# One chunk of 28 of the first two edge sums, read row by row on ScalarE's queue

## The chip, the cores and the metric

The kernel runs on one core of one Trainium2 chip. The metric is the device time of one execution in microseconds; three runs of the kernel before gave 5639.41 to 5645.19 us, median 5642.52. The core has five engines that each run a program of their own: TensorE (PE in the profile), VectorE (DVE), ScalarE (ACT), GpSimd (POOL) and SyncE (SP), which synchronise through semaphores. ScalarE and SyncE issue plain DMAs from their own instruction streams; GpSimd issues indirect DMAs, whose row numbers it reads from memory.

## What is computed

A graph of 6250 nodes with 256 features and 100,000 edges (`src`, `dst`, `edge_weight`) goes through four layers, each added to its input. What matters here is the first, two steps of a graph network:

```python
neigh = x[col]                                          # one row of 256 floats per edge
agg = jax.ops.segment_sum(neigh, row, num_segments=n)   # summed by the edge's other node
deg = jnp.maximum(segment_sum(ones, row), 1.0)[:, None]
h = (x + agg / deg) @ W.T + b                           # then a row norm, and silu
```

Both steps use the same `row` and `col`. A mixture of experts follows, then a third, weighted sum over the edges, and a feed-forward layer over half of the rows.

## The kernel before

The first stage sorts the edges by target node, so that the edges of one tile of 128 nodes lie together. After it, the source row numbers stand in `p.edge_row`, 128 partitions x 784 columns; a column is a *chunk* of 128 edges. The function `sum_over_edges` (line 730) is used three times, as `sum0`, `sum1` (both unweighted) and `sum2` (weighted).

In such a sum GpSimd issues one indirect DMA per chunk (line 888): it reads 128 rows of 1 KB from a table in DRAM (`xn` or `h1`) into one slot of the ring `got`, one row per partition. The ring has `SU` = 28 slots in `GROUPS` = 4 groups of `EU` = 7 chunks, so 784 chunks are 28 turns of the ring. From the fifth group on GpSimd waits on `s_free` before a group, until the group that used the slots before has been summed.

SyncE keeps the books (lines 817 to 835). In each turn it goes through the four groups in order: it waits on `s_sum` until the group two places back has been used, counts `s_free` up, then waits on `s_got[h]` until all seven gathers of the group have landed and counts `s_landed` up (`gate`, lines 104 to 108). All this stands in one program, so a wait for one group delays every later announcement and every later release.

TensorE multiplies, for each of 832 pieces (a chunk or a part of one that belongs to one tile of nodes), a 128 x 128 matrix of ones and zeros by the slot of the chunk (line 956). It reads the slot numbers and the number of landed groups that it needs from a plan that VectorE makes at the start of `sum0` (`plans`), by loads of sixteen and four registers (lines 944 and 947), and waits on `s_landed`. VectorE builds the matrices (line 1075) and adds the sums into `p.acc` (line 1118). ScalarE has no part in the two unweighted sums but for the start of `sum0`: it copies two transposed tables and clears `p.acc` (line 847), the last part of it after VectorE has finished the plan. Between the sums stand the dense stages (`gnn_dense`), where GpSimd issues scatters for the third sum's table. The stages follow one another with a barrier between them.

Other lines that the rows name: 235 (ScalarE's four loads of weights at the start), 267 (the last row of an input, 432 numbers to one partition), 299 (SyncE's loads of small parameters, issued one after the other), 1395 (in `gnn_dense`: loads of 128 rows at an address that depends on the loop's register), 1656 and 1678 (expert numbers loaded to a register; weights of an expert loaded only if it is another one than before, `cond=new`), 823 (SyncE's load of four numbers per turn).

Of the kernel before, what the change touches and what calls it, by code (L numbers as in the profile page):

```python
# [15 lines left out]
ALU = mybir.AluOpType  # L16
ACT = mybir.ActivationFunctionType
AX = mybir.AxisListType.X
F32 = mybir.dt.float32
# [3 lines left out]
I32 = mybir.dt.int32  # L23

P = 128
N = 6250
D = 256
# [3 lines left out]
NT = -(-N // P)  # L31
# [5 lines left out]
EU = 7  # L37
GROUPS = 4
SU = GROUPS * EU
HALF, QUARTERS = 4, 4  # L40
CH = EC
PLAN = HALF * QUARTERS
PIECES = -(-(E // P + NT) // (2 * PLAN)) * 2 * PLAN
QW = CH
BLOCK = 112
BLOCKS = CH // BLOCK
SE = 7
FLYING = 7

# [54 lines left out]
def gate(eng, sem, value, passed):  # L104


    eng.wait_ge(sem, value)
    eng.sem_inc(passed, 1)  # L108
# [618 lines left out]
    return eng.snap(register, min_val=1, max_val=most)  # L727


def sum_over_edges(p, source, order, weighted, table, own=None):  # L730

    nc, v = p.nc, p.nc.vector
    with ExitStack() as ctx:
        cols = D if weighted else D + 1
        fields = 2 if weighted else 1
        got = p.sb("got", [P, SU, cols], F32, ctx)
        onehot = p.sb("onehot", [P, QUARTERS * HALF, P], F32, ctx)
        spare = p.sb("spare", [P, 4], F32, ctx)  # L740

# [7 lines left out]
        s = lambda name: p.sem(name, ctx)  # L749
        s_got = [s(f"s_got{h}") for h in range(GROUPS)]  # L750

        s_added = [s(f"s_added{j}") for j in range(HALF)]
        s_ready, s_built, s_onehot, s_sum = s("s_ready"), s("s_built"), s("s_onehot"), s("s_sum")
        s_landed, s_free = s("s_landed"), s("s_free")
        if own is not None:
            own_rhs, own_biases = own
            own_row, own_flip = p.sb("own_row", [P, 2, D], F32, ctx), p.sb("own_flip", [P, 2, D], F32, ctx)
            own_bias = p.rec1[0:1, 0:D // 2, :].rearrange("a c f -> a (c f)").bitcast(F32)
            ps_flip = [p.ps(f"own_ps_flip{q}", [P, 512], ctx) for q in range(2)]
            ps_own = [p.ps(f"own_ps{q}", [P, 512], ctx) for q in range(2)]  # L760
            banks = banks + ps_flip + ps_own
            s_put, s_flip, s_copied, s_own, s_taken, s_kept = (
                s("own_" + x) for x in ("s_put", "s_flip", "s_copied", "s_own", "s_taken", "s_kept"))

        plan = p.plan[0:1, 0:PIECES // PLAN * (PLAN + QUARTERS)].rearrange("a (g v) -> a g v", v=PLAN + QUARTERS)
        freed = p.plan[0:1, PIECES // PLAN * (PLAN + QUARTERS):]
        if table is not None:
# [20 lines left out]
            row_i = room[0:1, at:at + PIECES].bitcast(I32)  # L788
# [27 lines left out]
        @block.sync  # L816
        def _(sp):
            if table is not None:
                sp.dma_start(raw, table.rearrange("(p q) a -> p q a", p=P)).then_inc(s_raw, 16)
                sp.wait_ge(s_plan, 3)  # L820

            def step(i):
                _, used = nc.values_load_multi_w_load_instructions(
                    freed[:, bass.ds(GROUPS * i, GROUPS)], (mybir.EngineType.SP,), min_val=0, max_val=PIECES // HALF,
                    skip_runtime_bounds_check_because="the table counts groups of four pieces, from one up")
                for h in range(GROUPS):
                    if not (isinstance(i, int) and h < 2):

                        sp.wait_ge(s_sum, at_least_one(sp, used[h], PIECES // HALF))
                        sp.sem_inc(s_free, 1)  # L830
                    gate(sp, s_got[h], 16 * EU * i + 16 * EU, s_landed)

            step(0)
            with sp.Fori(1, CH // SU) as i:
                step(i)

        @block.scalar
        def _(act):
            if table is not None:
                for k in range(fields):  # L840
                    act.wait_ge(s_turned, k + 1)
                    for a, n, bank in ((0, 512, 6), (512, BLOCKS * P - 512, 7)):
                        nc.scalar.activation(dense_flip[k][:, a:a + n], banks[bank][0:BLOCK, 0:n],
                                             ACT.Copy).then_inc(s_kept_flip, 1)

                def clear(a, b):
                    nc.scalar.activation(room[:, a:b], p.eps[:].to_broadcast([P, b - a]), ACT.Copy,
                                         scale=0.0).then_inc(s_zeroed, 1)

                clear(0, early)  # L850
                clear(at, NT * (D + 1))
                act.wait_ge(s_placed, 1)
                clear(early, at)

            def step(i, owns):
                for h in range(GROUPS):
                    q = h // 2
                    if h % 2 == 0 and q < owns:

                        nc.scalar.activation(own_row[:, q, :], flat(p.xb[:, bass.ds(2 * i + q, 1), :]),  # L860
                                             ACT.Copy).then_inc(s_put, 1)

                    if q < owns:
                        if h % 2 == 0:
                            act.wait_ge(s_flip, 2 * i + q + 1)
                            nc.scalar.activation(own_flip[:, q, :], ps_flip[q][:, 0:D], ACT.Copy).then_inc(s_copied, 1)
                        else:

                            gate(act, s_own, 2 * i + q + 1, s_taken)
                            nc.scalar.activation(flat(p.xb[:, bass.ds(2 * i + q, 1), :]), ps_own[q][:, 0:D],  # L870
                                                 ACT.Copy).then_inc(s_kept, 1)

            if own is not None:
                over_steps(act, step)
                act.wait_ge(s_kept, NT)

        @block.gpsimd
        def _(pool):
            if not weighted:
                pool.wait_ge(s_ready, 1)  # L880
            if table is not None:
                pool.wait_ge(s_table, 1)

            for g in range(CH // EU):
                if g >= GROUPS:
                    pool.wait_ge(s_free, g - GROUPS + 1)
                for c in range(EU * g, EU * (g + 1)):
                    pool.indirect_dma_start(got[:, c % SU, 0:D], None, source,  # L888
                                            bass.IndirectOffsetOnAxis(ap=p.edge_row[:, c:c + 1], axis=0)
                                            ).then_inc(s_got[g % GROUPS], 16)  # L890

        @block.tensor
        def _(pe):

            if table is not None:
# [14 lines left out]
                for half, (a, b) in enumerate(parts):  # L910
                    last = nc.tensor.matmul(banks[4 + half][:, 0:b - a], counts, ended[:, a:b], start=True, stop=True)
# [11 lines left out]
                for b in range(BLOCKS):  # L923
                    first, end = BLOCK * b, BLOCK * b + reach[b]
# [15 lines left out]
            def step(i, owns):  # L940
                for k in range(PER):
                    if k % QUARTERS == 0:
                        turn = flat(plan[:, bass.ds(2 * i + k // QUARTERS, 1), :])
                        _, where = nc.values_load_multi_w_load_instructions(
                            turn[:, 0:PLAN], (mybir.EngineType.PE,), min_val=0, max_val=SU - 1,
                            skip_runtime_bounds_check_because="the plan holds remainders by SU")
                        _, need = nc.values_load_multi_w_load_instructions(
                            turn[:, PLAN:], (mybir.EngineType.PE,), min_val=0, max_val=CH // EU,
                            skip_runtime_bounds_check_because="the plan counts groups of EU chunks, from one up")
# [32 lines left out]
        def _(dve):  # L982
# [53 lines left out]
            def plans(c):  # L1036
# [8 lines left out]
                                       in1=numbers.rearrange("a (g v) -> a g v", v=PLAN), op0=ALU.mult,  # L1045
                                       op1=ALU.add).then_inc(s_plan, 1)
                dve.wait_ge(s_plan, 2)
                last = numbers.rearrange("a (g q j) -> a g q j", q=QUARTERS, j=HALF)[:, :, :, HALF - 1]
                quarter = row_i[:, 0:PIECES // HALF].rearrange("a (g q) -> a g q", q=QUARTERS)
                c.link(v.tensor_scalar(quarter, last, 9363.0, None, ALU.mult))  # L1050
# [36 lines left out]
            if table is not None:  # L1087
                c = Chain(dve, s_dve)
# [1106 lines left out]

def build(nc, io, out):
    dram = {name: nc.dram_tensor(name, shape, dt).ap() for name, shape, dt in (
        ("table0", (P * QW, 1), I32), ("table1", (P * QW, 2), I32), ("xn", (NT * P, D), F32),
        ("h1", (NT * P, D), F32), ("x2", (NT * P, D), F32),
        ("moe_in", (MOE_TILES * FT, D), F32), ("moe_out", (MOE_TILES * FT + P, D), F32),  # L2200
        ("pair", (NT * P, 2 * D), F32))}
    with ExitStack() as ctx:
# [37 lines left out]
            source = io[name].rearrange("d a -> (d a)") if name == "L1_ffn_wr" else io[name]  # L2240
            p.small.append((row[:], source.partition_broadcast(P)))

        def stage(name, make, *args):

            p.stage = name + "_"
            with nc.cleanup_on_exit():  # L2246
                make(p, *args)

        stage("sort", sort_edges_and_normalize, io, dram)

        stage("sum0", sum_over_edges, dram["xn"], 0, False, dram["table0"])
        stage("gnn0", gnn_dense, 0, True, row_params["L0_gnn_b0"], row_params["L0_gnn_g0"],
              row_params["L0_gnn_beta0"], ACT.Silu, None, dram["h1"], (0, EC // 8))
        stage("sum1", sum_over_edges, dram["h1"], 0, False, None)
        stage("gnn1", gnn_dense, 1, True, row_params["L0_gnn_b1"], row_params["L0_gnn_g1"],
              row_params["L0_gnn_beta1"], ACT.Silu, io["x"], None, (EC // 8, EC // 4))

# [29 lines left out]
```

## Time and profile before

| | |
|---|---|
| median of three runs | 5642.52 us |
| the profiled execution, its own time | 5653.6 us |
| its span, first to last instruction | 5651.7 us |
| GpSimd busy | 3755.6 us (66%) |
| TensorE busy | 3509.4 us (62%), at a mean granted clock of 0.79 |
| VectorE busy | 2818.6 us (50%) |
| ScalarE busy | 831.1 us (15%) |
| moved by DMA | 497.38 MB, 88 GB/s |

Times in the profile count from the span's start. An engine's busy time leaves out the instructions of its sequencer: register operations, branches, semaphores, and the issue of DMAs on SyncE and ScalarE. Those are found under the engine's name with a q (SPq, ACTq) in the views of a single line and in the timeline. GpSimd's indirect DMAs do count as busy. A wait is put down to the instruction that ended it; "issue" is time in which the engine waited for nothing that the profile shows.

### The profile page before, as it was taken

To read this page: it belongs to the slowest core of one execution; us is meant where nothing else is said; L and a number is where in the kernel's file an instruction comes from. 1 tells how busy PE (TensorE), PEld (TensorE's weight loads), DVE (VectorE), ACT (ScalarE), POOL (GpSimd) and SP (SyncE) were. 2 spreads that over 40 slices of the span, in tenths; PEclk is the share of its full clock that TensorE was granted. 3 is DMA by queue.
4 is the path that set the end of the run, shared out by engine and by line. 5 is a ranking of instruction groups with operands and counts; after the bars stand their busy time and mean duration, and the time that the engine had idled before them with its cause. 6 is when DMAs were issued, how large, how long until landed. Compare 5 with 4: busy or idle time off the path is not lost. (4 is left out here: it accounts for less than half of the span.)

```text
span 5651.7 us, 63577 instructions
## 1 busy us (share of the span) xinstructions
PE 3509.4 (62%) x13693; PEld 2653.7 (47%) x13694; DVE 2818.6 (50%) x6837; ACT 831.1 (15%) x2066; POOL 3755.6 (66%) x3797
## 2 busy tenths in 40 slices
PE   6596455655562556655731699999146666656059
PEld 2254344444451444444531588888134444445047
DVE  9985444444465444444682011111465665556941
ACT  0296000000011000000141122222110000001412
POOL 3777677777767777777645777774567777774121
PEclk8798677777786777777855899999677887888579
DMA  4210233333313333333211322322433333332520
GB/s 175 51 15 0 73 102 103 104 102 103 104 42 98 103 103 103 103 102 103 59 46 69 110 68 64 97 64 64 149 117 100 99 100 99 100 99 59 165 86 18
DMA packets 290129, 497.38 MB, mean 88 GB/s; under 512 B 99253, under 2 KB 182880, under 8 KB 290048
## 3 DMA queue, kind: packets, MB, share of 16 engines
q0 software_dynamic: 163264, 345.19, 21.7%
q1 hardware_dynamic: 125696, 150.28, 8.3%
q10 hardware_dynamic: 1088, 1.05, 0.1%
q8 instruction: 25, 0.41, 0.0%
q14 instruction: 56, 0.46, 0.0%
HBM read 487.50 MB, written 92.89 MB: 103 GB/s over the span
## 5 line engine op out<-in xcount | busy, mean ns | idle before, releaser
L956 PE MATMUL sum_sums<-sum_got,sum_onehot 128*128 x4992 | 1705.4, 511 | 1315.8 <-SPq L108 947.3
L956 PEld LDWEIGHTS sum_sums<-sum_got,sum_onehot 128*128 128x128 f32 x4992 | 1265.9, 262 | 1734.6 <-issue 1481.5
L888 POOL DMA_INDIRECT sum_got<-xn,edge_row x1568 | 1557.1, 993 | 511.5 <-issue 476.7
L1118 DVE TENSOR_TENSOR acc<-acc,sum_sums 128x257 f32 (+1 forms) x2496 | 1053.8, 422 | 1423.9 <-PE sum_sums L956 1075.8
L1256 POOL DMA_INDIRECT table<-rec,addr x784 | 776.0, 990 | 278.9 <-issue 253.2
L888 POOL DMA_INDIRECT sum_got<-h,edge_row x784 | 759.6, 969 | 249.6 <-issue 238.5
L1256 POOL DMA_INDIRECT table<-sort_rec,sort_addr x392 | 393.0, 1003 | 198.5 <-issue 119.1
L1075 DVE TENSOR_TENSOR sum_onehot<-iota,edge_local 128x512 f32<-128x512 f32 x636 | 436.0, 686 | 21.5 <-PEq L2246 21.5
L1763 PE MATMUL moe_f_ps_y<-xb,moe_f_hT 128*128 128x256 f32 x1792 | 428.7, 382 | 0.0
L1747 PE MATMUL moe_f_ps_h<-moe_f_xT,xb 128*128 128x256 f32 x1792 | 424.0, 380 | 0.0
L1828 DVE TENSOR_TENSOR moe_f_y<-moe_f_ps_y,moe_b 128x256 f32<-128x256 f32 x112 | 42.4, 420 | 704.9 <-PE moe_f_ps_y L1763 704.9
L1763 PEld LDWEIGHTS moe_f_ps_y<-xb,moe_f_hT 128*128 128x128 f32 x1792 | 336.0, 190 | 56.0 <-issue 12.7
L1747 PEld LDWEIGHTS moe_f_ps_h<-moe_f_xT,xb 128*128 128x128 f32 x1792 | 337.1, 191 | 43.7
L1222 ACT ACTIVATE gnn_pr_spare<-eps 128x1 f32<-128x1 f32 x9 | 1.2, 192 | 2092.8 <-PEq L2246 2092.8
L310 PE MATMUL sort_placed<-acc 128*128 128x392 f16 x1576 | 264.5, 331 | 39.6 <-DVE acc L528 37.3
L1795 ACT ACTIVATE moe_f_hT<-moe_f_ps_h,moe_b 128x256 f32<-128x256 f32 x448 | 187.6, 470 | 627.9 <-PE moe_f_ps_h L1747 627.9
L252 ACT ACTIVATE acc<-acc,edge_row 128x128 f16<-128x128 f16 x784 | 256.4, 392 | 9.0 <-DVE acc L538 5.8
L310 PEld LDWEIGHTS sort_placed<-acc 128*128 128x128 f16 x1576 | 154.7, 98 | 149.4 <-issue 39.7
L1543 POOL DMA_INDIRECT moe_in<-xb,place_i x98 | 95.4, 973 | 130.4 <-DVE xb L609 101.7
L1595 POOL DMA_INDIRECT moe_out_c_got<-moe_out,place_i x98 | 95.3, 972 | 119.4 <-PEq L1553 89.8
L540 DVE TENSOR_SCALAR acc<-edge_local,edge_weight 128x784 f16<-128x784 f16 x392 | 164.9, 421 | 0.0
L1080 DVE TENSOR_TENSOR sum_onehot<-sum_onehot,edge_weight 128x512 f32<-128x512 f32 x212 | 147.0, 693 | 25.8
(481 smaller groups left out, 3171.3 us busy)
## 6 DMA issues: line engine op xcount, KB each, us to landing
xb<-in_L_ffn_W SPq DMA_DIRECT2D x112, 1024.0 KB
sum_got<-xn,edge_row POOLq DMA_INDIRECT x1568
moe_in<-acc SPq DMA_DIRECT2D x28, 512.0 KB, 9.3
moe_f_xin<-moe_in SPq DMA_DIRECT2D x56, 256.0 KB
moe_out<-moe_f_y SPq DMA_DIRECT2D x56, 256.0 KB
xn<-xb SPq DMA_DIRECT2D x14, 896.0 KB
table<-rec,addr POOLq DMA_INDIRECT x784, 2.2
sum_got<-h,edge_row POOLq DMA_INDIRECT x784
```

Of the source, the lines that this page charges most:

```text
L252: nc.scalar.activation(hot[:, j, CH + part * P:CH + (part + 1) * P], hot[:, j, CH + 2 * P:CH + 3 * P], ACT.Copy, scale=value[:, bass.ds(n, ...
L310: mm = nc.tensor.matmul(placed[part][:, half, 0:CH // 2], hot[:, slot, CH + part * P:CH + (part + 1) * P], hot[:, slot, half * (CH // 2):( ...
L540: nc.vector.tensor_scalar(hot[:, j, 0:CH], numbers, edge_col[:, at], None, ALU.is_equal).then_inc(s_hot, 1)
L888: pool.indirect_dma_start(got[:, c % SU, 0:D], None, source, bass.IndirectOffsetOnAxis(ap=p.edge_row[:, c:c + 1], axis=0)).then_inc(s_got[ ...
L956: mm = nc.tensor.matmul(sums[k % 2][j], onehot[:, (k % QUARTERS) * HALF + j, :], flat(got[:, bass.ds(where[n % PLAN], 1), :]), start=True, ...
L1075: ins = v.tensor_tensor(out, number, local, ALU.is_equal)
L1080: ins = v.tensor_tensor(out, out, weight, ALU.mult)
L1118: v.tensor_tensor(a, a, sums[k % 2][j], ALU.add).then_inc(s_added[j], 1)
L1256: pool.indirect_dma_start(self.table, bass.IndirectOffsetOnAxis(ap=self.addr[:, c:c + 1], axis=0), self.rec[:, c, :], None, bounds_check=l ...
L1747: mm = nc.tensor.matmul(ps_h[j // 2][:, j % 2, :], w1[:, wk, kb, j * P:(j + 1) * P], xT[:, k, kb, :], start=(kb == 0), stop=(kb == KB - 1))
L1763: mm = nc.tensor.matmul(ps_y[k][:, blk, :], hT[:, k, j, blk * P:(blk + 1) * P], w2[:, wk, j, :], start=False, stop=(j == HB - 1 and blk == 1))
L1795: nc.scalar.activation(hT[:, k, j, :], ps_h[j // 2][:, j % 2, :], func, bias=bias).then_inc(s_act, 1)
```

## The change

In `sum0` and `sum1` the last chunk of each turn (slot 27) is no longer gathered by GpSimd. Its 128 row numbers are read by ScalarE, eight at a time, from a small tile into registers, and ScalarE issues one DMA per row on its own queue, from `source[row]` to one partition of the slot. The ring gets a 29th slot: even turns use slot 27, odd turns slot 28; the plan's slot numbers are changed to match. SyncE, once the table of edges is there, writes the row numbers of the 28 chunks as a list to DRAM (`row_list`), in `sum0` alone; ScalarE reads 128 of them per turn into `row_numbers`. SyncE announces the fourth group of a turn when its six gathers and the 128 rows have landed, and its loop is written out for two turns. The third sum stays as it was.

```diff
+TURNS = CH // SU
+ROW_BATCH = 8
...
-        got = p.sb("got", [P, SU, cols], F32, ctx)
+        last_slot = SU - 1
+        got = p.sb("got", [P, SU + (by_row is not None), cols], F32, ctx)
...
+        if by_row is not None:
+            numbers_in = p.sb("row_numbers", [1, 2, P], I32, ctx)
+            s_listed, s_room = s("s_listed"), s("s_room")
+            s_numbers, s_rows = ([s(f"{name}{odd}") for odd in range(2)] for name in ("s_numbers", "s_rows"))
...
                 sp.dma_start(raw, table.rearrange("(p q) a -> p q a", p=P)).then_inc(s_raw, 16)
+            if by_row is not None and table is not None:
+                sp.wait_ge(s_table, 1)
+                sp.dma_start(by_row.rearrange("(c p) -> p c", p=P),
+                             p.edge_row[:].rearrange("p (c u) -> p c u", u=SU)[:, :, SU - 1],
+                             allow_slow_non_contiguous=True).then_inc(s_listed, 16)
+            if table is not None:
                 sp.wait_ge(s_plan, 3)
-            def step(i):
+            def step(i, rows_in=None):
...
                         sp.wait_ge(s_sum, at_least_one(sp, used[h], PIECES // HALF))
                         sp.sem_inc(s_free, 1)
-                    gate(sp, s_got[h], 16 * EU * i + 16 * EU, s_landed)
-            step(0)
-            with sp.Fori(1, CH // SU) as i:
-                step(i)
+                    if h == GROUPS - 1 and by_row is not None:
+                        sp.wait_ge(s_got[h], 16 * (EU - 1) * i + 16 * (EU - 1))
+                        turn, odd = rows_in
+                        gate(sp, s_rows[odd], 16 * P * turn + 16 * P, s_landed)
+                    else:
+                        gate(sp, s_got[h], 16 * EU * i + 16 * EU, s_landed)
+            if by_row is not None:
+                for odd in range(2):
+                    step(odd, (0, odd))
+                with sp.Fori(1, TURNS // 2) as j:
+                    for odd in range(2):
+                        step(sp.snap(2 * j + odd), (j, odd))
+            else:
+                step(0)
+                with sp.Fori(1, TURNS) as i:
+                    step(i)
...
+            def read_list(turn, odd):
+                act.dma_start(numbers_in[:, odd, :], by_row[bass.ds(2 * P * turn + odd * P, P)].unsqueeze(0)
+                              ).then_inc(s_numbers[odd], 16)
+            def read_rows(turn, odd, last=False):
+                gate(act, s_numbers[odd], 16 * turn + 16, s_room)
+                for first in range(0, P, ROW_BATCH):
+                    _, row = nc.values_load_multi_w_load_instructions(
+                        numbers_in[:, odd, first:first + ROW_BATCH], (mybir.EngineType.Activation,),
+                        min_val=0, max_val=NT * P - 1, skip_runtime_bounds_check_because="they are rows of the source")
+                    for u in range(ROW_BATCH):
+                        act.dma_start(got[first + u:first + u + 1, last_slot + odd, 0:D],
+                                      source[bass.ds(row[u], 1), :]).then_inc(s_rows[odd], 16)
+                if not last:
+                    read_list(turn + 1, odd)
+            def turns_by_row(turn, last=False):
+                for odd in range(2):
+                    gate(act, s_free, 2 * GROUPS * turn + (odd - 1) * GROUPS, s_room)
+                    read_rows(turn, odd, last)
+            if by_row is not None:
+                act.wait_ge(s_ready, 1)
+                if table is not None:
+                    act.wait_ge(s_listed, 16)
+                for odd in range(2):
+                    read_list(0, odd)
+                for odd in range(2):
+                    read_rows(0, odd)
+                with act.Fori(1, TURNS // 2 - 1) as j:
+                    turns_by_row(j)
+                turns_by_row(TURNS // 2 - 1, True)
...
-                for c in range(EU * g, EU * (g + 1)):
+                for c in range(EU * g, EU * (g + 1) - (by_row is not None and g % GROUPS == GROUPS - 1)):
                     pool.indirect_dma_start(got[:, c % SU, 0:D], None, source,
                                             bass.IndirectOffsetOnAxis(ap=p.edge_row[:, c:c + 1], axis=0)
...
-                            turn[:, 0:PLAN], (mybir.EngineType.PE,), min_val=0, max_val=SU - 1,
-                            skip_runtime_bounds_check_because="the plan holds remainders by SU")
+                            turn[:, 0:PLAN], (mybir.EngineType.PE,), min_val=0, max_val=SU - (by_row is None),
+                            skip_runtime_bounds_check_because="the plan holds remainders by SU, and SU for the odd slot")
...
+                if by_row is not None:
+                    where = plan[:, :, 0:PLAN]
+                    odd_turn = row_i.rearrange("a (g v) -> a g v", v=PLAN)
+                    c.link(v.tensor_single_scalar(row_i, row_i, 1, ALU.bitwise_and))
+                    c.link(v.scalar_tensor_tensor(out=odd_turn, in0=where, scalar=float(last_slot), in1=odd_turn,
+                                                  op0=ALU.is_ge, op1=ALU.mult))
+                    c.link(v.tensor_tensor(where, where, odd_turn, ALU.add))
...
-        stage("sum0", sum_over_edges, dram["xn"], 0, False, dram["table0"])
+        stage("sum0", sum_over_edges, dram["xn"], 0, False, dram["table0"], None, by_row=dram["row_list"])
-        stage("sum1", sum_over_edges, dram["h1"], 0, False, None)
+        stage("sum1", sum_over_edges, dram["h1"], 0, False, None, by_row=dram["row_list"])
```

## Rows read from the trace of the kernel before

**Rows 1.** The page: busy time by engine, and GpSimd and ScalarE in 40 slices (tenths).
```profile
PE 3509.4 (62%) x13693; PEld 2653.7 (47%) x13694; DVE 2818.6 (50%) x6837; ACT 831.1 (15%) x2066; POOL 3755.6 (66%) x3797
ACT  0296000000011000000141122222110000001412
POOL 3777677777767777777645777774567777774121
```

**Rows 2.** Busy in the two sums: stretch, length, PE, PEld, DVE, ACT, POOL, clock, DMA.
```profile
610.40:1609.00 998.60, 585.57 (x1681) 437.50 (x1681) 481.93 (x1066) 11.86 (x5) 759.93 (x784) 0.76 0.36 103
1764.50:2762.70 998.20, 583.29 (x1648) 436.48 (x1648) 478.01 (x1031) 0.00 (x0) 759.60 (x784) 0.75 0.36 103
```

**Rows 3.** Waits from 640 to 1600 us, SyncE's among them: us in total, times, longest.
```profile
PE sum_sums L956 <- SPq L108: 311.0, 82, 7.2
POOL sum_got L888 <- issue: 229.7, 754, 0.3
SPq L108 <- DMA sum_got<-xn,edge_row: 648.6, 107, 9.1
```

**Rows 4.** Line 1395, a looped load at register addresses: ns min/median/max, first and last start.
```profile
L1395 SPq FUSED_REGOPS  x70: 55/55/71, 2842.3 to 5295.8; - x70
L1395 SPq MOVE gnn_pr_rows<-in_x x35: 29/29/38, 2842.4 to 2891.8; - x35
L1395 SPq DMA_DIRECT2D gnn_pr_rows<-in_x x35: 332/333/353, 2842.5 to 2891.9; - x35
DMA to landing us min/median/max: 2.0/2.0/2.1
```

**Rows 5.** Line 267, the loads of a single row, same columns.
```profile
L267 SPq DMA_DIRECT2D sort_key<-in_src x1: 228/228/228, 2.7 to 2.7; - x1
L267 SPq DMA_DIRECT2D sort_key<-in_dst x1: 388/388/388, 3.8 to 3.8; - x1
L267 SPq DMA_DIRECT2D edge_weight<-in_edge_weight x1: 252/252/252, 5.1 to 5.1; - x1
```

**Rows 6.** Timeline of ScalarE's first loads: start us, duration us, instruction.
```profile
1.79 0.49 ACTq L235 DMA_DIRECT2D acc<-in_L_gnn_W_self  x1
2.31 0.50 ACTq L235 DMA_DIRECT2D acc<-in_L_gnn_W_msg  x1
```

**Rows 7.** Timeline of SyncE's 48 small loads: the first and the last.
```profile
267.21 0.39 SPq L299 DMA_DIRECT2D Wr<-in_L_ffn_Wr  x1
...
292.28 0.43 SPq L299 DMA_DIRECT2D row_L_ffn_wr<-in_L_ffn_wr  x1
```

**Rows 8.** Register loads of 1, 4 and 16 values (lines 1656, 823, 944).
```profile
L1656 ACTq TENSOR_LOAD <-tile_of x56: 264/268/492, 3147.7 to 3960.6; - x56
L823 SPq TENSOR_LOAD <-plan x84: 294/298/504, 620.7 to 5133.4; - x84
L944 PEldq TENSOR_LOAD <-plan x156: 1102/1106/1297, 620.9 to 5152.4; - x156
```

**Rows 9.** Line 1678, the conditional load of an expert's weights.
```profile
L1678 SPq FUSED_REGOPS  x56: 133/138/138, 3148.7 to 3947.8; - x56
L1678 SPq DMA_DIRECT2D xb<-in_L_ffn_W x56: 91/97/422, 3149.0 to 3948.1; - x56
```

**Rows 10.** Timeline of VectorE, preparation of the first sum.
```profile
623.86 1.08 DVE L1056 TENSOR_TENSOR acc<-acc,sum_sums 128x512 f32<-128x512 f32 x2 [3.23 <-PE sum_sums L934]
```

**Rows 11.** Timeline of ScalarE, its last clearing in the first sum.
```profile
627.82 6.26 ACT L847 ACTIVATE acc<-eps 128x7270 f32<-128x7270 f32 x1 [9.76 <-DVE edge_local L1068]
```

**Rows 12.** Timeline of GpSimd: last gather of each sum, and the second sum's first.
```profile
1607.93 0.94 POOL L888 DMA_INDIRECT sum_got<-xn,edge_row  x1 [0.30 <-issue]
...
1764.48 0.98 POOL L888 DMA_INDIRECT sum_got<-h,edge_row  x1 [11.04 <-DVE sum_got L1086]
...
2761.66 0.95 POOL L888 DMA_INDIRECT sum_got<-h,edge_row  x1 [0.30 <-issue]
```

**Rows 13.** SyncE's wait for the last small load.
```profile
SPq L139 <- DMA row_L_ffn_wr<-in_L_ffn_wr: 6.7, 1, 6.7
```

More of the change, by code:

```diff
@@ L727, in at_least_one, with sum_over_edges @@
     return eng.snap(register, min_val=1, max_val=most)
-def sum_over_edges(p, source, order, weighted, table, own=None):
+def sum_over_edges(p, source, order, weighted, table, own=None, by_row=None):
     nc, v = p.nc, p.nc.vector
@@ L2197, in build @@
     dram = {name: nc.dram_tensor(name, shape, dt).ap() for name, shape, dt in (
-        ("table0", (P * QW, 1), I32), ("table1", (P * QW, 2), I32), ("xn", (NT * P, D), F32),
+        ("table0", (P * QW, 1), I32), ("row_list", (TURNS * P,), I32), ("table1", (P * QW, 2), I32), ("xn", (NT * P, D), F32),
         ("h1", (NT * P, D), F32), ("x2", (NT * P, D), F32),
@@ L2241, in build, with stage @@
             p.small.append((row[:], source.partition_broadcast(P)))
-        def stage(name, make, *args):
+        def stage(name, make, *args, **more):
             p.stage = name + "_"
             with nc.cleanup_on_exit():
-                make(p, *args)
+                make(p, *args, **more)
         stage("sort", sort_edges_and_normalize, io, dram)
-        stage("sum0", sum_over_edges, dram["xn"], 0, False, dram["table0"])
+        stage("sum0", sum_over_edges, dram["xn"], 0, False, dram["table0"], None, by_row=dram["row_list"])
         stage("gnn0", gnn_dense, 0, True, row_params["L0_gnn_b0"], row_params["L0_gnn_g0"],
               row_params["L0_gnn_beta0"], ACT.Silu, None, dram["h1"], (0, EC // 8))
-        stage("sum1", sum_over_edges, dram["h1"], 0, False, None)
+        stage("sum1", sum_over_edges, dram["h1"], 0, False, None, by_row=dram["row_list"])
         stage("gnn1", gnn_dense, 1, True, row_params["L0_gnn_b1"], row_params["L0_gnn_g1"],
```

## The prediction

> **What bounds the kernel now.** I read the page first: over the whole span GpSimd is the busiest engine (66%) and ScalarE the idlest (15%); in the slices of the sums GpSimd's digit is mostly 7 and ScalarE's 0 [rows 1]. The table by stage says more: the two sums that the change touches last 998.6 and 998.2 us, and in each GpSimd issues 784 gathers (759.9 and 759.6 us busy) while TensorE has 585.6 and 583.3 us of work, VectorE 481.9 and 478.0, ScalarE 11.9 and 0, and the DMA engines are 36% busy [rows 2]. The quarter that GpSimd seems idle is no wait: from 640 to 1600 us its 754 pauses are all "issue", 229.7 us, 0.3 us each, none for a free slot. SyncE, which announces landed groups, waits 648.6 us for the gathers, and TensorE 311.0 us for SyncE's announcements [rows 3]. So GpSimd issues back to back, one gather costs 998.6 / 784 = 1.274 us, and a turn of the ring (28 chunks) lasts 35.7 us; all else keeps up with it. Whether other work that must be done once per turn shows in the time depends only on whether it takes more than that.
>
> **What the change removes.** One gather of each 28 in both sums: 28 x 1.274 = 35.7 us in each, 71.3 us together. A turn of GpSimd falls to 27 x 1.274 = 34.4 us. The gain is real only if the 128 rows of the 28th chunk are issued in 34.4 us too, at 34.4 / 128 = 0.269 us a row, loads of the row numbers included.
>
> **What it adds on ScalarE, per row.** ScalarE's program is in order, so a row costs the sum of its instructions. Its address comes from a register, and the nearest thing in the trace is L1395, a SyncE load at a register address in a loop: a fused register operation (55 ns), a MOVE (29) and the DMA instruction (333, for 128 rows of 1 KB) [rows 4]. Here every row needs such a triple, for each has its own address. The DMA instruction I take from L267, the only loads of a single row: 228, 252 and 388 ns [rows 5], the middle one. Those are SyncE's; ScalarE's own loads took 0.49 and 0.50 us [rows 6] where SyncE's small ones took 0.39 and 0.43 [rows 7], so I add a little: 264. Between two instructions ScalarE leaves 2.31 - 1.79 - 0.49 = 0.03 us [rows 6], three times per row, 90 ns. Sum: 55 + 29 + 264 + 90 = 438 ns, of which register work and gaps are 174.
>
> **Per batch of eight and per turn.** Eight rows begin with a load of eight registers. One value took ScalarE 268 ns, four took SyncE 298, sixteen took TensorE's queue 1106 [rows 8]. Twice the price of four is 0.60 us: 16 x 0.60 = 9.6 us a turn. The next list's DMA and the two gates I put at 0.4. A turn on ScalarE is then 128 x 0.438 + 9.6 + 0.4 = 56.1 + 10.0 = 66.1 us, nearly twice GpSimd's 34.4.
>
> **Bounds of that price.** From below: L1678 is a conditional load, and where its condition is false, and nothing moves, the DMA instruction still takes 91 ns [rows 9]. With it, and eight values at the price of four and a gap (0.33): 128 x (55 + 29 + 91 + 90) = 33.9, plus 5.3, is 39.2 us a turn, still above 34.4. From above: 388 for the DMA [rows 5], 138 for the fused operation, as for a loaded expert number [rows 9], gaps of 40, sixteen values' price for eight: 128 x 0.675 + 16 x 1.14 = 104.6 us. I stay at 66.1, next to the single-row loads.
>
> **What is late next.** ScalarE has two slots of its own and needs only that the turn before last be summed, so it runs without pause. SyncE announces the fourth group of a turn when the rows have landed; behind that wait stand its later announcements and releases, so TensorE, VectorE and GpSimd all wait for ScalarE, and all have room in 66 us. Costed at nothing: SyncE's second gate per turn (it waits most of the time, [rows 3]); three short VectorE steps on the plan, hidden in VectorE's wait of 3.23 us for TensorE [rows 10], at most those few us once if it is gone; the list written once to DRAM while ScalarE is still clearing `acc`, which else would move the first row only.
>
> **The sum.** In the first sum ScalarE's clearing ends at 627.82 + 6.26 = 634.1 [rows 11]; its lists land about 2.0 us after issue (as L1395's, [rows 4]), so rows begin at about 636.5 and end at 636.5 + 28 x 66.1. Before, the last gather ended at 1607.93 + 0.94 = 1608.9 [rows 12]; what follows (landing, last pieces) I take as the same. Difference: 28 x 66.1 - 972.4 = +878 us. In the second sum ScalarE starts with GpSimd at 1764.5, its first row at about 1767; the last gather ended at 2761.66 + 0.95 = 2762.6 [rows 12]: 28 x 66.1 - 995.6 = +855. Together 56 x 66.1 - 1968 = +1733 us. The third sum, the dense stages and their scatters stay. Against the profiled execution (5653.6 us; span 5651.7) that is 7387; the median of the runs lies 11.1 below that execution, so the forecast is 7375 us.
>
> [...]
>
> **Rivals.**
> (1) Slower much more: completion sets the rate, not issue. Each row is a DMA of its own, and if ScalarE's queue took them one at a time, at the 2.0 us from issue to landing [rows 4], a turn would be 256 us and the kernel 5642.5 + 56 x 256 - 1968 = 18,010 us. Against it: 48 small loads were issued from 267.21 to 292.28 us, one per 0.53 us, and the last cost a wait of only 6.7 us [rows 7, 13]. So loads overlap, and at worst a queue finishes one in (25.1 + 6.7) / 48 = 0.66 us, for loads of up to 128 rows; that is 85 us a turn. [...]
> (2) Faster: a row costs ScalarE at most 0.269 us with everything. GpSimd's 34.4 us sets the turn again and the kernel gains 71.3 us: 5571 us. For it: ScalarE has nothing else to do [rows 2], and two slots mean that none of its time is lost. Against it: the register loads leave (34.4 - 10.0) / 128 = 0.191 us a row, less than the shortest single-row DMA instruction (228) before any register work. It decides at 0.269 us a row.
> (3) Slower, but mildly: issue nearly as cheap as the load that moves nothing. 39.2 to 50 us a turn: 5870 to 6475 us. Only the 91 ns of [rows 9] speaks for it.
> (4) No change: the rows are hidden, but each of the 27 gathers grows by 1/27, 47 ns, because ScalarE's small packets stand before GpSimd's: 5642 us. DMA engines at 36% [rows 2] speak against it.
>
> **How the numbers follow.** The forecast, ScalarE's issue at 50 to 85 us a turn, is 6475 to 8435 us: 0.75. Rival 3: 0.08. Rival 2: 0.09. Rival 1, with all over 85 us a turn: 0.06. Rival 4: 0.02. The range 6250 to 8500 us holds the forecast and the upper part of rival 3, about 0.78, and leaves out the faster case. A difference of 0.2% (11 us) is about what a measurement of this kernel can tell from none. Faster 0.09, same 0.02, slower 0.89.
>
> **What would show it.** In the profile of the changed kernel: two sums of about 1850 us; ScalarE's queue full of register operations, MOVEs and DMA instructions without waits between; rows spaced by 0.44 us, loads of eight at 0.6 us; GpSimd pausing in each turn for free slots; SyncE and TensorE waiting for the row DMAs. Wrong at the first step if GpSimd still issues without pause; wrong in size if rows come at under 0.27 or over 0.6 us; rival 1 if ScalarE's DMA instructions stretch to microseconds, or SyncE waits long after the last row of a turn is issued.

## The result and the profile after

The changed kernel takes 7518.66 us (median of 9 runs, 7494.85 to 7543.62) beside 5645.73 for the kernel before: a ratio of 1.332 (95% interval 1.330 to 1.335), 1873 us slower. Forecast were 7375 us. The profiled execution has a span of 7508.1 us. On its page (busy time by engine, then ScalarE and GpSimd in 40 slices) the lines that answer to [rows 1] are:

```profile
PE 3591.2 (48%) x13693; PEld 2717.9 (36%) x13694; DVE 2819.2 (38%) x6840; ACT 831.1 (11%) x2066; POOL 3693.0 (49%) x3741
ACT  0670000000000010000000000312222110000122
POOL 4774333333333453333343334377775577777321
```

GpSimd's 7 of the first two sums has become a 3, over some 10 slices for each sum instead of 7, and a slice is now 188 us long instead of 141. ScalarE still shows 0: the issue of DMAs is not counted as busy. The stretches from the first to the last gather of the two sums, columns as in [rows 2]:

```profile
609.70:2555.90 1946.20, 629.31 (x1681) 470.71 (x1681) 485.54 (x1074) 11.86 (x5) 733.66 (x756) 0.63 0.19 53
2719.70:4623.00 1903.30, 624.01 (x1648) 468.97 (x1648) 479.74 (x1036) 0.00 (x0) 731.98 (x756) 0.63 0.19 54
```

The same number of matmuls, 28 gathers fewer, and 948 and 905 us more. TensorE's mean granted clock fell from 0.76 and 0.75 to 0.63, and its busy time in the first sum rose by 44 us (585.57 to 629.31); that is not what fills the time, for TensorE is busy for a third of it and else waits, most of all for SyncE. The waits of 700 to 2500 us, TensorE's, GpSimd's and SyncE's (us in total, times, longest), beside [rows 3]:

```profile
PE sum_sums L1015 <- SPq L110: 1246.9, 102, 56.7
POOL sum_got L947 <- SPq L844: 972.5, 102, 52.4
POOL sum_got L947 <- issue: 178.6, 586, 0.3
SPq L110 <- DMA sum_got<-xn,edge_row: 809.4, 76, 11.5
SPq L110 <- DMA sum_got<-xn: 593.9, 27, 59.0
```

GpSimd, which never waited for a slot, now waits 972.5 of 1800 us, and SyncE's new wait is for the single rows (`sum_got<-xn` without an index). ScalarE's queue, per line (ns min/median/max):

```profile
L888 ACTq TENSOR_LOAD <-sum_row_numbers x896: 712/825/892, 632.7 to 4628.2; - x180
L892 ACTq FUSED_REGOPS  x7168: 37/37/43, 633.5 to 4631.9; - x200
L892 ACTq MOVE sum_got<-xn x3584: 29/29/29, 633.6 to 2566.5; - x200
L892 ACTq DMA_DIRECT2D sum_got<-xn x3584: 228/229/484, 633.7 to 2566.5; - x200
L892 ACTq DMA_DIRECT2D sum_got<-h x3584: 222/222/482, 2721.5 to 4632.1; - x200
```

A row is 37 + 29 + 229 and three gaps of 0.03: 385 ns. Counted one by one, 3136 of the first sum's 3584 DMAs take 0.23 to 0.25 us and 448 take 0.46 to 0.48: one in eight, always the first behind a register load. ScalarE's timeline has the first row of the first sum and the last rows of both (start, duration):

```profile
633.66 0.47 ACTq L892 DMA_DIRECT2D sum_got<-xn  x1
...
2566.14 0.61 ACTq L892 DMA_DIRECT2D sum_got<-xn  x2
...
4630.92 1.36 ACTq L892 DMA_DIRECT2D sum_got<-h  x4
```

From its first to its last row a turn of ScalarE lasts 66.3 us; from turn to turn 69.1 in the first sum and 68.3 in the second. GpSimd needs 34.4.

### The profile page after: what moved, and what is told of

The parts are those of the page before. It is cut to its first block and busy times, and to the rows that moved or that the text cites. A ratio compares the mean times of both kernels' runs of the same rounds, so it can differ in the third digit from the quotient of the medians.

```text
span 7508.1 us, 86296 instructions
## 1 busy us (share of the span) xinstructions
PE 3591.2 (48%) x13693; PEld 2717.9 (36%) x13694; DVE 2819.2 (38%) x6840; ACT 831.1 (11%) x2066; POOL 3693.0 (49%) x3741
## 5 line engine op out<-in xcount | busy, mean ns | idle before, releaser
L1015 PE MATMUL sum_sums<-sum_got,sum_onehot 128*128 x4992 | 1788.8, 531 | 3091.7 <-SPq L110 2904.9
L1015 PEld LDWEIGHTS sum_sums<-sum_got,sum_onehot 128*128 128x128 f32 x4992 | 1331.4, 275 | 3528.8 <-issue 3249.5
L947 POOL DMA_INDIRECT sum_got<-xn,edge_row x1540 | 1521.2, 988 | 1485.4 <-SPq L844 1014.7
L947 POOL DMA_INDIRECT sum_got<-h,edge_row x756 | 732.0, 968 | 1182.3 <-SPq L844 973.4
L1278 PE MATMUL gnn_pr_psout<-wT,gnn_pr_flip 128*128 128x256 f32 x588 | 154.1, 387 | 0.0
```

The costliest lines, as they stand in the source:

```text
L947: pool.indirect_dma_start(got[:, c % SU, 0:D], None, source, bass.IndirectOffsetOnAxis(ap=p.edge_row[:, c:c + 1], axis=0)).then_inc(s_got[ ...
L1015: mm = nc.tensor.matmul(sums[k % 2][j], onehot[:, (k % QUARTERS) * HALF + j, :], flat(got[:, bass.ds(where[n % PLAN], 1), :]), start=True, ...
L1278: last = nc.tensor.matmul(self.ps_out[BANK[u]][:, 0:self.cols], self.flip[:, u, (k * KB + kb) * P:(k * KB + kb + 1) * P], self.rhs[k][kb], ...
```

## The experiments

The expectations use the time of a turn, T: the kernel before plus 56 x T - 1997, where 1997 is what makes the changed kernel's T of 69.1 come out at 7519. Where the kernel before ran beside them it took 5645 to 5656 us.

**Sixteen numbers per load (e1).** `ROW_BATCH = 8` becomes 16.

> Sixteen row numbers per register load instead of eight, eight loads per turn instead of sixteen; nothing else. In the changed kernel a load of eight takes 0.825 us where the forecast had 0.60, and the first DMA after a load takes 0.462 us where the others take 0.229. Theory A (each change between a register load and DMAs costs a fixed time, about 0.23 us on the load and 0.235 on the DMA): 8 x (1.33 + 0.03 + 0.235) = 12.8 us a turn in place of 17.4, a turn of 64.5 us, about 7260 us. Theory B (the load is paid per value, 0.103 us each, and every eighth DMA is slow because of the queue): 8 x 1.68 + 16 x 0.235 = 17.2 us, a turn of 68.9 us, about 7510 us.

Measured 7232 us, ratio 1.278 (1.276 to 1.280), T = 64.1. In the profile the load of sixteen takes 1297 ns, and 224 of the first sum's 3584 row DMAs are slow, one per load:

```profile
L888 ACTq TENSOR_LOAD <-sum_row_numbers x448: 1186/1297/1360, 630.2 to 4364.7; - x150
```

That is theory A: the slow DMA goes with the load, not with the eighth place in the queue. From eight to sixteen values the load grows by (1297 - 825) / 8 = 59 ns per value.

**One load per turn (e2).**

```diff
                 for first in range(0, P, ROW_BATCH):
-                    _, row = nc.values_load_multi_w_load_instructions(
+                    if first == 0:
+                        _, row = nc.values_load_multi_w_load_instructions(
```

> One register load of eight numbers per turn, whose values are used for all 128 rows, so the wrong rows are read; as many DMAs as before. Theory A: only the first DMA of a turn is slow, a turn of 128 x 0.385 + 1.1 + 2.4 = 52.8 us, about 6605 us. Theory B: every eighth DMA stays at 0.46 us, a turn of 56.3 us, about 6800 us. Theory C (the rows' completion on one DMA engine sets the rate, not the issue): the turn stays at about 69 us, 7520 us.

Measured 6652 us, 1.176 (1.174 to 1.178). The kernel reads the wrong rows, but as many. Its time looks like theory A, and 28 slow DMAs per sum bear out that part of it. The agreement in time is chance: ScalarE issued a turn's rows in 41.8 us, not 52.8, and then waited, with T = 52.8. Something else set that.

**32 rows per turn (e3).** The loop over batches ends at `ROWS = 32`, SyncE waits for `16 * ROWS` per turn, and the slot is set to ones first; the other 96 rows of the chunk are not read.

> Only the first 32 of the 128 rows of each turn are read (the other partitions of the slot hold ones); GpSimd gathers 27 as in the changed kernel. Theory (ScalarE's issue is the only thing that is late): 32 x 0.385 + 4 x 1.09 + 2.4 = 19.1 us a turn lies under GpSimd's 34.4, and the kernel gains what one gather in 28 is worth: 71 us, about 5575 us. Rival (27 gathers beside row DMAs are each slower, or the wait for rows in SyncE's program costs by itself): 5646 us or more.

Measured 6623 us, 1.171 (1.169 to 1.173): nearly 1000 us slower than before with a quarter of the row DMAs, issued within 15.6 us of a turn of 52. The theory fell. The rival's range holds the time, but its reasons fell too: a gather takes GpSimd 0.97 to 0.98 us, as before (0.97), and from 700 to 1500 us SyncE has no wait for single rows. GpSimd's timeline shows what was new (start, duration, and the idle time before with what ended it; the pauses among 1212 to 1267 us):

```profile
1212.40 0.95 POOL L948 DMA_INDIRECT sum_got<-xn,edge_row  x1 [6.22 <-SPq L845]
...
1227.18 0.95 POOL L948 DMA_INDIRECT sum_got<-xn,edge_row  x1 [6.29 <-SPq L845]
...
1241.19 0.95 POOL L948 DMA_INDIRECT sum_got<-xn,edge_row  x1 [6.29 <-SPq L845]
...
1255.99 0.95 POOL L948 DMA_INDIRECT sum_got<-xn,edge_row  x1 [6.31 <-SPq L845]
...
1266.98 0.94 POOL L948 DMA_INDIRECT sum_got<-xn,edge_row  x1 [2.27 <-SPq L845]
```

GpSimd issues one group and stops until that group has landed and TensorE has summed on. SyncE's releases, its increments of `s_free`, give the reason. The line that makes them, in the kernel before and in e3 (number, ns min/median/max, first and last start; all three sums):

```profile
L830 SPq EVENT_SEMAPHORE  x330: 17/17/17, 636.7 to 5163.5; - x165
L845 SPq EVENT_SEMAPHORE  x326: 17/17/17, 637.0 to 6137.8; - x163
```

Four are missing, two in each of the two sums, and the changed kernel has 326 as well. In e3's first sum none stands between 643.19 and 670.76 us, while the fourth, fifth and sixth group are announced. SyncE's program skips the releases in `if not (isinstance(i, int) and h < 2)`, meant for the first turn. The kernel before writes out `step(0)` alone and loops from 1. The changed kernel writes out `step(0)` and `step(1)`, both with a plain number, so the second turn skips two releases as well. `s_free` stays two short to the end, and a ring of four groups works as one of two.

**GpSimd gathers all 28 (e4).** The changed kernel, with the 28th chunk gathered too, into a spare slot.

> As the changed kernel, but GpSimd gathers the 28th chunk as well, into a spare slot that nobody reads. Theory (ScalarE's 69 us per turn cover GpSimd): the removed gathers are worth nothing in this kernel, no change, 7519 us within 20. Rival (GpSimd's share of the turn counts too): 35.7 us per sum more, about 7590 us.

Measured 7513 us, 1.328 (1.326 to 1.330): the removed gathers are worth nothing here.

**The releases restored (e5), also with 32 rows (e6), and lost without anything else (e9).** In e5 and e6:

```diff
-                    if not (isinstance(i, int) and h < 2):
+                    if not (isinstance(i, int) and i == 0 and h < 2):
```

In e9, the kernel before, for the first two sums (the third keeps its loop):

```diff
-            step(0)
-            with sp.Fori(1, CH // SU) as i:
-                step(i)
...
+            else:
+                step(0)
+                step(1)
+                with sp.Fori(2, CH // SU) as i:
+                    step(i)
```

> The changed kernel with the two lost releases restored: SyncE's first turns are written out as step(0) and step(1), and the condition that skips the releases of the first two groups also holds in step(1), so s_free stays two short to the end; here it holds in step(0) alone. Theory (ScalarE's issue, 69.1 us a turn, hides the short ring): no change, about 7520 us, within 30. Rival (the short ring also delays ScalarE's slot): the turn falls by several us, 7400 us or less.

> As e3 (32 of the 128 rows per turn, the rest of the slot holds ones), with the two releases restored. Theory (the 52 us per turn of e3 come from the two lost releases and from nothing else): GpSimd's 27 gathers set the turn at 34.4 us, about 5585 us. Rival (the rows, or SyncE's second wait, hold the ring back): 6600 us as e3.

> The kernel before, with nothing of the change but the two lost releases in the first two sums (step(0) and step(1) written out, loop from 2). Theory (the short ring alone makes GpSimd wait for each group to land and be summed): a turn of 52.6 us as in e3, 5656 + 56 x (52.6 - 35.7) = about 6600 us. Rival (GpSimd has room for two releases fewer): 5656 us.

Measured: e5 7512 us, 1.328 (1.325 to 1.330); e6 5578 us, 0.987 (0.985 to 0.988); e9 6693 us, 1.184 (1.183 to 1.186). SyncE's releases in e5, and GpSimd's waits, for a slot in e5 (700 to 2500 us), all of them in e6 and for a slot in e9 (both 700 to 1500 us):

```profile
L844 SPq EVENT_SEMAPHORE  x330: 17/17/17, 634.1 to 7026.0; - x165
POOL sum_got L947 <- SPq L844: 918.6, 28, 41.0
```

```profile
POOL sum_got L948 <- issue: 191.8, 629, 0.3
```

```profile
POOL sum_got L894 <- SPq L830: 306.6, 58, 6.3
```

In e5 one pause per turn of up to 41 us stands where the changed kernel had four per turn, 102 in all, and the time is nearly the same: ScalarE's turn hides the short ring. In e6, which like e3 leaves out 96 rows of each such chunk, GpSimd never waits for a slot, and the time is 73 us shorter than before, where one gather in 28 is worth 71. In e9 the short ring alone costs 1042 us; it exceeds e3 by 70 us, about what the 28 gathers per sum cost that e3 does not make. So the change has two costs, and the smaller one lies hidden under the larger.

**One load per turn again (e10), and 72 rows (e11), with the releases.**

> As e2 (one register load of eight numbers per turn, reused for all 128 rows, so the wrong rows are read), with the two lost releases restored. e2 came out at 6652 us, near theory A's 6605, but its turn of 52.8 us is also the turn of the short ring (e3), so it did not tell the two apart; its rows were issued within 41.8 us, 0.327 us each, as the address of a reused register is worked out once. Theory A without the short ring: 44 us a turn, about 6120 us. If something else of the rows set the 52.8 us: 6650 us as e2.

> As e6, with 72 of the 128 rows per turn instead of 32: beyond the point where ScalarE's turn passes GpSimd's 34.4 us. Theory (the turn is the longer of the two): 9 batches x 4.15 + 2.6 = 39.9 us, so 5652 + 56 x 39.9 - 1997 = about 5890 us. Rival (GpSimd's time and ScalarE's add up in part, or the gain stays up to a larger number of rows): over 5950, or under 5650.

Measured: e10 6137 us, 1.086 (1.083 to 1.088), T = 44.7 and 43.8 in the two sums; e11 5885 us, 1.041 (1.038 to 1.044), T = 39.7. GpSimd's waits for a slot, about one per turn, in e10 (700 to 1800 us) and e11 (700 to 1500 us):

```profile
POOL sum_got L948 <- SPq L844: 257.0, 26, 16.2
POOL sum_got L948 <- SPq L845: 111.5, 20, 10.8
```

With the ring whole, a turn is the longer of GpSimd's 34.4 us and ScalarE's batches.

**A version that beats both: every other turn (e7).** Rows replace one gather of 56, in odd turns, so that ScalarE has two of GpSimd's turns for one chunk; the releases are restored as in e5, and plan, list and waits follow. The essential lines:

```diff
-ROW_BATCH = 8
+ROW_BATCH = 16
...
-                        act.dma_start(got[first + u:first + u + 1, last_slot + odd, 0:D],
+                        act.dma_start(got[first + u:first + u + 1, SU + odd, 0:D],
...
-                for c in range(EU * g, EU * (g + 1) - (by_row is not None and g % GROUPS == GROUPS - 1)):
+                for c in range(EU * g, EU * (g + 1) - (by_row is not None and g % (2 * GROUPS) == 2 * GROUPS - 1)):
```

> One chunk of 56 instead of 28 by row, in odd turns only (two slots of their own, 28 and 29), sixteen numbers per register load, releases restored. Theory: ScalarE needs 64.1 us for its chunk (e1), GpSimd 55 x 1.274 = 70.1 us for the two turns, so the rows are hidden and 14 gathers per sum are saved, 2 x 14 x 1.274 = 35.7 us: about 5620 us beside 5656, a ratio of 0.9937. Rival (each gather is slower beside row DMAs, or the first chunk comes late and the ring never makes it up): 5650 us or more.

Measured 5609 us beside 5652, ratio 0.9925 (0.9913 to 0.9937); its sums last 980.8 and 979.2 us from first to last gather, 17.6 and 19.0 less than before, 36.6 together, where 35.7 were expected. The whole gain is 43 us (36 to 49 by the interval): small, but clear of none. Its waits of 700 to 1500 us, GpSimd's and SyncE's for the rows:

```profile
POOL sum_got L952 <- issue: 191.7, 629, 0.3
SPq L111 <- DMA sum_got<-xn: 12.9, 1, 12.9
```

GpSimd never waits for a slot; SyncE waited once for rows in this stretch, early in the sum (until 757.6 us), and GpSimd did not feel it.

## Why the prediction held, and where it failed

**The bound** was read rightly: GpSimd's turn, and a price that counts only beyond it. With the ring whole, e6 and e11 show both sides of that point. **Direction, mechanism and size** came out: ScalarE's in-order issue is the turn, 69.1 us where 66.1 were forecast, and the loss 1873 us where 1733 were. The terms did not all hold:

- A row: forecast 438 ns, measured 385. The DMA instruction took 229, as the shortest of [rows 5], not 264, so ScalarE pays no more than SyncE for a single row (its 0.49 and 0.50 of [rows 6] were loads of 256 KB); the fused operation 37, not 55. 6.8 us a turn too much.
- A load of eight: 0.60 forecast, 0.825 + 0.03 measured; 4.1 us too little.
- The first DMA behind a load, 0.46 instead of 0.23: not foreseen, 16 x 0.235 = 3.8 us a turn.
- Between turns and in pauses: 0.4 forecast, 2.4 measured. Part of it is 2.6 us in every second turn, where the loop jumps back, and some pauses of 0.3 us inside.
- The first row: forecast at 636.5 us, measured at 633.66. ScalarE's queue did not wait for its own clearing (627.07 to 633.33), as its first register load started at 632.7. That is 2.8 us, once.

The errors have both signs, so the sum is nearer than its terms, which is luck. Per sum it gave +878 and +855; from the last gather of before to the last row of after it is 2566.8 - 1608.9 = +957.9, and in the second sum (4632.3 - 2719.7) - (2762.6 - 1764.5) = +914.5 us [rows 12].

**"What is late next" failed in one step.** The prediction says nothing of SyncE's two written-out turns, and so puts them at nothing without a reason; they lose two releases in each sum. In this kernel that is hidden (e5), so the time did not suffer. Rival (2) did: with rows at no more than 0.269 us each I priced this change at 5571 us, and it would have been about 6620 (e3). There were two conditions for a gain, and it named one. That GpSimd would pause for slots was right, but three of four pauses are the short ring's (102 against 28).

**The rivals.** (1) is out: with 72 to 128 rows per turn the row DMAs that do not follow a load stay at 0.22 to 0.30 us, in e2 and e10 they follow each other at 0.319 us, and in every turn of the changed kernel's first sum SyncE's wait for the rows ends 1.0 to 1.3 us after the last one is issued; completion does not set the rate. (3) is out by the 229 ns. (4) is out by e6: gathers beside 32 row DMAs a turn are no slower (0.968 us each from 700 to 1500 us; 0.969 before). The Trainium skill, page "DMA: Bandwidth & Descriptors", section "Issuing engines are not separate DMA queues", says that starting DMAs from several engines saves only the time to initiate them, usually small beside the DMA itself. In this trace it is not small: initiating a turn's rows, register loads included, takes 66.3 of the turn's 69.1 us.

## What to carry to other kernels

Price a small DMA by its issue: on an idle engine's queue 128 single-row loads are 66 us of sequencer time, where one indirect gather of the same rows is 1.27. Offload only what the helper finishes within the main engine's turn, and leave margin for register loads (e7 does, at one chunk in 56). When a loop's first turns are written out anew, count the semaphore's increments in the trace: a ring short of releases shows as one pause per group, and a slower partner hides it.

## What the runs showed of the hardware that I had not expected

A register load between DMAs is dear on both sides: 825 ns for eight values and 1297 for sixteen, and 0.235 us more on the DMA behind it; a single value took 268 in [rows 8]. The Trainium skill gives a floor of about 600 ns for such loads (page "DMA: Bandwidth & Descriptors", section "Latency and other measured facts"); the 268 ns of [rows 8] are under it. Why the DMA behind a load is slow stays open: e1, e2 and e10 show that it goes with the load, not why. A row whose register had already been used for an address was issued in 0.319 us instead of 0.385, since the fused operation fell away (448 of them in e10, 7168 in the changed kernel).
